# Half of the keys turned by VectorE and DMA instead of TensorE, with the first pieces split finer and two projection steps moved ahead

## Chip, cores, metric

One core of one Trainium2 chip. The metric is device time in microseconds of one execution: the median of three runs before the change is 240.08 us (240.08 to 240.15).

## What is computed

Two layers on a latent array x of 2 batches x 32 rows x 512 columns, each part after a layer norm (no affine) and added to x:

```python
x = x + L0_xattn(ln(x), ctx)      # fake-quantised matmul of x with the context
x = x + L0_attn(ln(x))            # 32 heads of 16
x = x + L0_ffn(ln(x))             # routed experts and a shared one
x = x + L1_xattn(ln(x), ctx, mask)
x = x + L1_attn(ln(x))            # attention over heads
x = x + L1_ffn(ln(x))             # a matmul and low-rank updates

# L1_xattn
q = rmsnorm(x @ Wq.T)             # 32 heads of 128
k = rmsnorm(ctx @ Wk.T)           # 8 heads of 128, 512 positions per batch
v = ctx @ Wv.T
scores = q @ k.T / sqrt(128) + mask
out = softmax(scores) @ v @ Wo.T
```

The keys and values of the fourth part depend on the context alone. Their projection (1024 rows x 512 by 512 x 2048) is the largest matmul of the kernel.

## The kernel before

It is written instruction by instruction, each engine with its own program, and the engines meet at semaphores only. The program of TensorE (PE) sets the order of the work.

**K/V as filler.** The projection of K and V is cut into 32 units (128 context rows x 512 output columns) of 4 steps, so 128 steps in all. A step is one 128-row piece of the contraction and three matmuls, because both operands are split into a high and a low float32r part: high x high, high x low, low x high (line 372). Units 0 to 7 are the first half of V, 8 to 23 are K (keys 0 to 15, of which 8 to 15 are the second half of the heads), 24 to 31 the rest of V. The table `FILL` says how many of these steps stand at each named place of the program of PE, between the matmuls of the first three parts, so that PE has work while the other engines compute. Whatever is left stands in `rest`, ahead of the attention. `fill(name)` is the loop on PE (line 348), and `evac(name)` is its answer on ACT, DVE and POOL: what each does for the units that end within that place.

**What a K unit costs after its matmuls.** ACT copies it from PSUM into one of three buffers `kn` (line 1130) and squares it by heads (line 1138). POOL makes the reciprocal root (line 1337). DVE scales the rows (line 776). Then PE turns it with four 128x128 transposes through PSUM bank 2 (line 381, placed by `turned(n)` after step n = 4u + 13 of its unit), and ACT copies bank 2 into `kT` (line 1121).

**The first matmuls.** `PIECES` are the parts of context and weights in the order in which they are loaded, on the queues of SP and ACT. For each piece ACT makes the high part by a rounding copy (line 1154), and DVE the low part by a subtraction (line 786). PE warms up on constants (line 429), then does the first step of units 0 to 3 (lines 388 to 396), then `start2` and `start3`. After these it turns the quantised x (line 440), and then come `quant` and `quant2`, whose first step of unit 4 needs the low part of the second context half. That low part is the DVE's next work after the quantised x (lines 859, 860).

**x turned.** At five places PE turns the normalised x (line 410), does a last filler (`ln1`, `ln2b`, `ln3b`), and waits for ACT to copy the result to `xT` (line 1159). ACT's program has `evac("ln2")` ahead of the second copy (lines 1211, 1212).

**Attention (line 650).** In sixteen turns PE makes the scores of unit k (line 657), turns the probabilities of unit k-2 (line 667) and multiplies those of unit k-3 with V (line 676). DVE adds the mask and finds the row bound in one instruction (line 1019), ACT takes the exponent (line 1286), DVE scales the rows (line 1027) and, for an older unit, copies the output (line 1011). ACT copies the turned probabilities (line 1295). The mask is loaded into a buffer of `kn` after the last key is turned (line 327).

## Time and profile before

| | |
|---|---|
| median of 3 runs | 240.08 us |
| the profiled execution, its own time | 240.33 us |
| its span in the trace | 238.4 us |
| PE busy | 230.3 us, 97% |
| PE weight loads (they overlap PE) | 156.2 us, 66% |
| DVE, ACT, POOL busy | 112.6, 114.7, 29.6 us |
| granted TensorE clock, mean | 0.996 |
| DMA moved | 52.86 MB |

The span is what the trace covers of the profiled execution, and 1.93 us lie around it. PE is busy nearly throughout, so the question at each place is whether PE has to wait there, and how many instructions it has.

### The profile page before, as it was taken

The numbers are of one execution on the slowest core, as the hardware profiler recorded it, in microseconds if no ns is written. First come the engines' busy times: TensorE is split into PE (matmuls) and PEld (weight loads), VectorE is DVE, ScalarE is ACT, GpSimd is POOL, SyncE is SP. The second block draws the span as 40 slices with busy tenths as digits, with TensorE's granted clock in tenths as the row PEclk, the third lists the DMA queues.
The fourth block names the chain that finished last, engine by engine and source line by source line (L and its number), as shares of the span: only waits on it lengthen the run. The fifth ranks groups of instructions, "written<-read, shape, count | busy, mean of one in ns | idle before, by whom it ended". The sixth has DMA issues, their size and how long they took to land.

```text
span 238.4 us, 4424 instructions
## 1 busy us (share of the span) xinstructions
PE 230.3 (97%) x1725; PEld 156.2 (66%) x1725; DVE 112.6 (47%) x331; ACT 114.7 (48%) x320; POOL 29.6 (12%) x49
## 2 busy tenths in 40 slices
PE   6999999999999999999999999999999999999993
PEld 5878767778545565633577888875776767755551
DVE  1889816535497410624351420016652626066862
ACT  4579243755742341534488853236575666401210
POOL 1000011234202020331324320000000000000000
PEclk9999999999999999999999999999999999999998
DMA  6999988908799999979940001006999000023000
GB/s 211 371 402 419 418 357 294 410 10 293 301 352 382 425 430 419 422 246 419 411 199 0 0 4 44 0 0 208 397 420 377 14 0 0 3 51 129 5 3 22
DMA packets 12357, 52.86 MB, mean 222 GB/s; under 512 B 1264, under 2 KB 4720, under 8 KB 7344
## 3 DMA queue, kind: packets, MB, share of 16 engines
q1 hardware_dynamic: 11824, 51.72, 56.2%
q10 hardware_dynamic: 512, 0.85, 1.0%
q8 instruction: 14, 0.23, 0.4%
q14 instruction: 7, 0.06, 0.1%
HBM read 52.44 MB, written 0.13 MB: 221 GB/s over the span
## 4 chain that ended last, share of the span: by engine, by line
PE 89%; DVE 3%; ACT 3%; DMA 2%; issue 2%; DVEq 0%; ACTq 0%
PE ps L372 35%; PE ps L676 6%; PE ps L612 6%; PE ps L524 6%; PE ps L657 6%; PE ps L633 5%; PE ps L424 4%; PE ps L574 3%; PE ps L667 3%; PE ps L381 3%; PE ps L401 2%; DMA kT<-in_kv 2%; PE ps L646 2%; PE ps L733 1%; PE ps L476 1%
## 5 line engine op out<-in xcount | busy, mean ns | idle before, releaser
L372 PE MATMUL ps<-wsp,cts 128*128 128x512 f32 x372 | 93.3, 400 | 0.0
L372 PEld LDWEIGHTS ps<-wsp,cts 128*128 128x128 f32 x372 | 67.7, 188 | 16.4 <-issue 2.1
L1019 DVE CUSTOM_DVE_ANT_0 r<-ps,kn 128x512 f32<-128x512 f32 x16 | 11.1, 691 | 29.2 <-PE ps L657 29.2
L776 DVE TENSOR_SCALAR kn<-kn,sc 128x128 f32<-128x128 f32 x64 | 13.9, 279 | 13.8 <-POOL sc L1337 13.7
L1286 ACT ACTIVATE r<-r,sc 128x512 f32<-128x512 f32 x16 | 11.6, 724 | 16.1 <-DVE sc L1019 16.1
L1138 ACT ACTIVATE ksq<-kn 128x128 f32<-128x128 f32 x64 | 19.0, 298 | 0.5
L1143 ACT ACTIVATE V<-ps 128x512 f32<-128x512 f32 x16 | 9.3, 595 | 16.8 <-PE ps L372 16.8
L676 PE MATMUL ps<-r,V 128*128 128x128 f32 x128 | 17.0, 277 | 0.1
L1337 POOL TENSOR_TENSOR sc<-sc 128x4 f32<-128x4 f32 x16 | 16.6, 1039 | 1.3
L657 PE MATMUL ps<-kT,r 128*128 128x512 f32 x32 | 16.5, 602 | 0.0
L676 PEld LDWEIGHTS ps<-r,V 128*128 128x128 f32 x128 | 15.5, 192 | 0.5 <-ACT r L1295 0.5
L1130 ACT ACTIVATE kn<-ps 128x512 f32<-128x512 f32 x16 | 9.5, 595 | 10.5 <-PE ps L372 10.5
L667 PEld LDWEIGHTS ps<-cst,r 128*128 128x128 f32 x64 | 7.8, 141 | 8.8 <-issue 4.6
L1121 ACT ACTIVATE kT<-ps 128x512 f32<-128x512 f32 x16 | 9.4, 589 | 7.0 <-PE ps L381 7.0
L612 PE MATMUL ps<-ring,xT 128*64 128x512 f32 x56 | 12.7, 598 | 0.0
L1363 POOL TENSOR_TENSOR sc<-sc 128x1 f32<-128x1 f32 x2 | 1.1, 554 | 89.5 <-DVE sc L818 89.5
L1138 ACT ACTIVATION_READ_ACCUMULATOR ksq<-kn 128x1 f32 x64 | 12.0, 187 | 0.0
L1333 POOL TENSOR_SCALAR sc<-sc 128x4 f32<-128x4 f32 x16 | 4.2, 265 | 60.1 <-ACT ksq L1138 59.2
L524 PE MATMUL ps<-ring,xT 128*64 128x512 f32 x48 | 11.1, 595 | 0.0
L633 PE MATMUL ps<-ring,lastw 128*64 128x256 f32 x96 | 11.0, 382 | 0.0
L381 PE MATMUL ps<-cst,kn 128*128 128x128 f32 x64 | 9.6, 272 | 0.7 <-ACT kT L1121 0.7
L1295 ACT ACTIVATE r<-ps 128x512 f32<-128x512 f32 x16 | 9.3, 579 | 2.2 <-PE ps L667 2.1
(231 smaller groups left out, 303.2 us busy)
## 6 DMA issues: line engine op xcount, KB each, us to landing
ring<-in_items SPq DMA_DIRECT2D x28, 1024.0 KB, 8.0
lastw<-in_l1w SPq DMA_DIRECT2D x5, 1024.0 KB, 12.0
V<-in_items SPq DMA_DIRECT2D x4, 1024.0 KB, 8.8
kT<-in_kv SPq DMA_DIRECT2D x9, 256.0 KB, 7.1
V<-in_ctx SPq DMA_DIRECT2D x2, 1024.0 KB, 9.9
kT<-in_kv SPq DMA_DIRECT2D x4, 512.0 KB, 9.9
lastw<-in_items SPq DMA_DIRECT2D x2, 1024.0 KB, 7.6
r<-in_fb SPq DMA_DIRECT2D x1, 1408.0 KB, 5.8
```

Of the source, the lines that this page charges most:

```text
L372: mm = pe.matmul(unit_bank(u), a, w, start=(kc == 0 and q == 0), stop=(kc == KC - 1 and q == 2))
L381: mm = pe.transpose(ps[:, 2, P * j:P * j + P], kn[:, ki % 3, P * j:P * j + P], ident)
L524: mm = pe.matmul(ps[T * h:T * h + T, n, :], xT[:, 2 * a + k, :], w[:, k, h, :], start=(a == 0 and k == 0), stop=(a == 1 and k == 1))
L612: mm = pe.matmul(ps[T * h:T * h + T, (3, 4, 6, 7)[m], :], xT[:, 2 * a + k, :], w[:, k, h, :], start=(a == 0 and k == 0), stop=(a == 1 and ...
L633: mm = pe.matmul(halves(7)[h], otx[:, GH * g + j, :], w[:, j, 256 * h:256 * h + 256], start=(g == 0 and j == 0), stop=(g == KVH - 3 and j ...
L657: pe.matmul(bank(SBANKS[k % 3]), qTx[:, g, b, :], kT[:, g, b, :], start=True, stop=True).then_inc(s["sx_done"], 1)
L667: mm = pe.transpose(ps[:, (2, 5)[u % 2], P * j:P * j + P], pb[u % 3][:, P * j:P * j + P], ident)
L676: mm = pe.matmul(ps[:, 3 + u % 2, 0:P], V[:, g // 4, 4 * b + j, HD * (g % 4):HD * (g % 4) + HD], ptb[u % 2][:, P * j:P * j + P], start=(j ...
L776: ins = dve.tensor_scalar(cols, cols, rk[v % 2][:, g:g + 1], None, ALU.mult)
L1138: ins = act.activation(ksq[:, head], kn[:, k % 3, head], ACT.Square, scale=float(HD ** -0.5), accum_out=kms[k % 2][:, g:g + 1])
L1286: act.activation(pb[u % 3], pb[u % 3], ACT.Exp, bias=pmx[:, u:u + 1], scale=-1.0, accum_out=psm[:, u:u + 1]).then_inc(s["pexp_done"], 1)
L1337: pool.tensor_tensor(rk[k % 2], kms[k % 2], nhalf, ALU.pow).then_inc(s["rk_ready"], 1)
```

## The change

- **Keys 8 to 15.** PE turns only keys 0 to 7, and ACT copies only these. For keys 8 to 15 DVE, after scaling the rows, turns the 32x32 blocks of the unit in one instruction, which writes every fourth column of a staging area (line 814 of the new kernel). SP then puts the blocks in their places with 16 DMAs of 64 KB for each batch (`move_keys`): the first batch stages in the other batch's place in `kT`, the second in slot 0 of the ring. The positions within a row of scores come out in another order, so for units 8 to 15 of the attention DVE reads the scores in PSUM with a step of four elements.
- **SP.** The last two loads of the ring ahead of the attention (items 29 and 30) now stand behind the two batches of moves, the mask between the two.
- **First pieces.** The first context and the first weight piece are loaded in halves. DVE makes the high part of the weight halves, ACT that of the context halves, and PE begins with eight matmuls of 256 columns in place of four of 512. The third weight load goes from ACT's queue to SP's. The warm-up is 61 matmuls of 76 columns in place of 33 of 140.
- **Two steps.** `start3` has 8 steps in place of 6, `quant` 2 in place of 4, `quant2` 12 in place of 10, `rest` 45 in place of 47. So from `start3` on, every place holds other steps than before, two further on.
- **Smaller.** DVE makes the low part of the third weight part after the first expert sum. It scales the rows of attention unit 0 ahead of the score of unit 1.

```diff
-FILL = [("start", 4), ("start2", 4), ("start3", 6), ("quant", 4), ("quant2", 10), ("mix", 7), ("mix2", 1), ("ln1", 1), ("heads", 3), ("soft1", 6), ("pv1", 3),
-        ("ln2", 9), ("ln2b", 1), ("route", 0), ("ffn1", 2), ("ffn2", 0), ("ffn3", 3), ("ffn4", 2), ("ln3", 5), ("ln3b", 1), ("q0", 5), ("rest", 47), ("last", 4)]
+FILL = [("start", 4), ("start2", 4), ("start3", 8), ("quant", 2), ("quant2", 12), ("mix", 7), ("mix2", 1), ("ln1", 1), ("heads", 3), ("soft1", 6), ("pv1", 3),
+        ("ln2", 9), ("ln2b", 1), ("route", 0), ("ffn1", 2), ("ffn2", 0), ("ffn3", 3), ("ffn4", 2), ("ln3", 5), ("ln3b", 1), ("q0", 5), ("rest", 45), ("last", 4)]
-WARM = [("first", 33), ("norm4", 5), ("turn4", 3), ("soft2", 9), ("pv2", 1), ("lo", 3), ("move", 2), ("norm5", 5), ("turn5", 3), ("rank", 2)]
+WARM = [("first", 61), ("norm4", 5), ("turn4", 3), ("soft2", 9), ("pv2", 1), ("lo", 3), ("move", 2), ("norm5", 5), ("turn5", 3), ("rank", 2)]
+MOVED = TILES
+MOVES = 16
...
-        PIECES = [((name, 0), 512 * kc, 512) for kc in range(KC) for name in "cw"]
+        PIECES = [((name, 0), 256 * h, 256) for name in "cw" for h in range(2)]
+        PIECES += [((name, 0), 512 * kc, 512) for kc in range(1, KC) for name in "cw"]
...
-        ACT_LOADS = (1, 3, 5)
-        ACT_SPLIT_AFTER = {4: (13,), 18: (16,), 21: (17,)}
-        DVE_SPLIT_AFTER = {14: (14, 15), 18: (16,), 21: (17,)}
+        ACT_LOADS = (2, 3, 5)
+        ACT_SPLIT_AFTER = {4: (15,), 18: (18,), 21: (19,)}
+        DVE_SPLIT_AFTER = {18: (18,), 21: (19,)}
...
+        k_blocks = {2: kT[:, 4:8, 1, :], 3: ring[:, 0, :].rearrange("p (g n) -> p g n", g=4)}
...
         def turned(n):
-            return key_of(n // 4 - 3) if n % 4 == 1 else None
+            k = key_of(n // 4 - 3) if n % 4 == 1 else None
+            return k if k is not None and k < MOVED else None
+        def moved(u):
+            return key_of(u) is not None and key_of(u) >= MOVED
...
+            def move_keys(m):
+                sp.wait_ge(s["k_turned"], 4 * m - 4)
+                b = m - 2
+                for i in range(4):
+                    src = k_blocks[m][S * i:S * i + S].rearrange("p g (j n) -> p j g n", j=4)
+                    for j in range(4):
+                        sp.dma_start(kT[S * j:S * j + S, 4:8, b, P * i:P * i + P], src[:, j])\
+                          .then_inc(s[f"k_in{m}"], 16)
...
-            for i in range(9, ITEMS - 8 + SLOTS):
+            for i in range(9, I_XO + 3):
                 load_item(i)
-            sp.wait_ge(s["kT_psum"], KUNITS)
+            move_keys(2)
+            sp.wait_ge(s["k_turned"], MOVED)
             for g in range(4):
                 sp.dma_start(nmask[S * g:S * g + S, :], mask_d).then_inc(s["mask_in"], 16)
+            sp.wait_ge(s["k_in2"], 16 * MOVES)
+            move_keys(3)
+            sp.wait_ge(s["k_in3"], 16 * MOVES)
+            for i in range(I_XO + 3, ITEMS - 8 + SLOTS):
+                load_item(i)
...
                 chi, clo = (v[:, 0:512] for v in hi_lo["c", 0])
-                pe.wait_ge(s["high_done"], 2)
-                for c in range(4):
-                    pe.matmul(unit_bank(c), chi[:, P * c:P * c + P], whi, start=True, stop=False)
-                wait_low(pe, 0)
+                for h in range(2):
+                    pe.wait_ge(s["w_first"], h + 1)
+                    for c in range(4):
+                        if h == 0 and c % 2 == 0:
+                            pe.wait_ge(s["high_done"], c // 2 + 1)
+                        pe.matmul(unit_bank(c)[:, 256 * h:256 * h + 256], chi[:, P * c:P * c + P], whi[:, 256 * h:256 * h + 256],
+                                  start=(h == 0), stop=False, skip_group_check=True)
                 wait_low(pe, 1)
...
-            warm("first", 7, kn[:, 0, 0:256].bitcast(BF16), 140)
+            warm("first", 7, kn[:, 0, 0:256].bitcast(BF16), 76)
...
-            pe.wait_ge(s["kT_ready"], KUNITS)
+            pe.wait_ge(s["kT_ready"], MOVED)
...
+                    if g == 4:
+                        pe.wait_ge(s[f"k_in{2 + b}"], 16 * MOVES)
...
                         ins.then_inc(s["kn_ready"], 1)
+                        if moved(u - 1):
+                            dve.wait_ge(s["kn_ready"], v + 1)
+                            if v == 12:
+                                dve.wait_ge(s["item_used"], I_XO - 1)
+                            dve.transpose(k_blocks[v // 4].rearrange("p g (j r c) -> p c g j r", c=4, r=S)[:, v % 4],
+                                          kn[:, v % 3, :].rearrange("p (g j r) -> p g j r", j=4, r=S))\
+                               .then_inc(s["k_turned"], 1)
...
-            for i in range(8):
+            for i in range(2, 4):
+                key, lo, n = PIECES[i]
+                dve.wait_ge(s[f"raw_in{i}"], 16)
+                dve.tensor_copy(hi_lo[key][0][:, lo:lo + n], raw[key][:, lo:lo + n]).then_inc(s["w_first"], 1)
+            for key in (("c", 0), ("w", 0)):
...
+                dve.tensor_tensor(low[:, 0:512], raw[key][:, 0:512], hi[:, 0:512].bitcast(F32),
+                                  ALU.subtract).then_inc(s["low_done"], 2)
+            for i in range(4, 10):
                 split(i)
...
             inner(0)
+            split(16)
+            split(17)
             evac("ffn1")
...
             for u in range(NU + 2):
+                if u == 1:
+                    scale_rows(0)
                 if u < NU:
...
-                    dve.tensor_tensor_reduce(pb[u % 3], bank(SBANKS[u % 3]), nmask, 1.0, 3.0e38, ALU.add, ALU.min,
-                                             pmx[:, u:u + 1]).then_inc(s["pmax_ready"], 1)
+                    scores = bank(SBANKS[u % 3])
+                    if u < TILES:
+                        dve.tensor_tensor_reduce(pb[u % 3], scores, nmask, 1.0, 3.0e38, ALU.add, ALU.min,
+                                                 pmx[:, u:u + 1]).then_inc(s["pmax_ready"], 1)
+                    else:
+                        rows = [v.rearrange("p (c n) -> p c n", c=4) for v in (pb[u % 3], nmask)]
+                        dve.tensor_tensor_reduce(rows[0], scores.rearrange("p (n c) -> p c n", c=4), rows[1], 1.0, 3.0e38,
+                                                 ALU.add, ALU.min, pmx[:, u:u + 1]).then_inc(s["pmax_ready"], 1)
...
-                if u >= 1 and u <= NU:
+                if u >= 2 and u <= NU:
+                    scale_rows(u - 1)
...
                         if k >= 3:
-                            act.wait_ge(s["kT_psum"], k - 2)
+                            act.wait_ge(s["kT_psum"], min(k - 2, MOVED))
+                        if k - 3 >= MOVED:
+                            act.wait_ge(s["k_turned"], k - 2 - MOVED)
```

Three places where the order of the instructions changes. In all rows `kn` is the buffer of a K unit, `cts` and `wsp` are the split context and weights of the filler, `ps` is PSUM.

PE ahead of the second copy of x, before: the last filler of `ln2`, the transposes of key 3 (`ps<-cst,kn`), the transposes of x (`ps<-cst,xnw`), `ln2b`, the router.

```order
L372 MATMUL ps<-wsp,cts 128x512 x12
L381 MATMUL ps<-cst,kn 128x128 x4
L410 MATMUL ps<-cst,xnw 128x64 x4
L372 MATMUL ps<-wsp,cts 128x512 x3
L512 MATMUL ps<-rw_t,xT 64x16 x8
```

The same place now:

```order
L407 MATMUL ps<-cst,kn 128x128 x4
L397 MATMUL ps<-wsp,cts 128x512 x6
L440 MATMUL ps<-cst,xnw 128x64 x4
L397 MATMUL ps<-wsp,cts 128x512 x3
L542 MATMUL ps<-rw_t,xT 64x16 x8
```

The transposes of key 3 now come six matmuls earlier, and the last of these six ends unit 14, a K unit.

ACT at the same place, before: copy and squares of a K unit (`kn<-ps`, `ksq,sc<-kn`), the copy of a turned key (`kT<-ps`), the copy of x (`xT<-ps`).

```order
L1130 ACTIVATE kn<-ps 128x512
L1138 ACTIVATE ksq,sc<-kn 128x128 x4
L1121 ACTIVATE kT<-ps 128x4x128
L1159 ACTIVATE xT<-ps 128x256
L1215 ACTIVATE sc<-sc 128x16
```

And now:

```order
L1185 ACTIVATE kT<-ps 128x4x128
L1196 ACTIVATE kn<-ps 128x512
L1204 ACTIVATE ksq,sc<-kn 128x128 x4
L1225 ACTIVATE xT<-ps 128x256
L1281 ACTIVATE sc<-sc 128x16
```

What stands right ahead of the copy of x was the copy of one turned key, and is now the copy and the four squares of unit 14.

PE from the last queries on, before (`ps<-cst,r` are the transposes of queries; from the last row on, transposes and twelve matmuls alternate until key 15):

```order
L372 MATMUL ps<-wsp,cts 128x512 x6
L381 MATMUL ps<-cst,kn 128x128 x4
L372 MATMUL ps<-wsp,cts 128x512 x9
L602 MATMUL ps<-cst,r 128x128 x4
L372 MATMUL ps<-wsp,cts 128x512 x3
L381 MATMUL ps<-cst,kn 128x128 x4
L372 MATMUL ps<-wsp,cts 128x512 x12
```

And now, up to the first scores:

```order
L397 MATMUL ps<-wsp,cts 128x512 x15
L632 MATMUL ps<-cst,r 128x128 x4
L397 MATMUL ps<-wsp,cts 128x512 x135
L689 MATMUL ps<-kT,r 128x512
```

The eight groups of transposes in `rest` are gone, and the filler runs through.

## Rows read from the trace of the kernel before

**Rows 1.** The page, the chain that ended last, by engine.

```profile
PE 89%; DVE 3%; ACT 3%; DMA 2%; issue 2%; DVEq 0%; ACTq 0%
```

**Rows 2.** The chain in order of time, the start: start us, us, what.

```profile
9.02 6.80 PE ps L372 x30
...
16.04 9.97 PE ps L372 x42
26.01 0.98 PE ps L449 x16
```

**Rows 3.** Timeline of 0 to 22 us: start, us, instruction, idle before and releaser.

```profile
1.18 3.59 PE L401 MATMUL ps<-kn 128*128 128x140 bf16 x33 [1.18 <-DVE kn L833]
...
10.40 0.69 DVE L786 TENSOR_TENSOR wsp<-kT,wsp 128x512 fp32r<-128x512 f32 x1 [0.44 <-ACT wsp L1154]
...
16.78 2.50 DVE L786 TENSOR_TENSOR cts<-kT,cts 128x512 fp32r<-128x512 f32 x4
...
17.52 4.44 PEld L372 LDWEIGHTS ps<-wsp,cts 128*128 128x128 f32 x20 [0.33 <-DVE cts L786]
```

**Rows 4.** The chain in order of time, `rest` and the first score.

```profile
129.02 0.43 PE ps L381 x4
...
145.40 12.27 PE ps L372 x54
157.67 0.86 PE ps L657 x2
```

**Rows 5.** Timeline of PE, 116 to 146 us.

```profile
120.39 0.60 PE L602 MATMUL ps<-cst,r 128*128 128x128 f32 x4
...
125.63 0.63 PE L381 MATMUL ps<-cst,kn 128*128 128x128 f32 x4 [0.74 <-ACT kT L1121]
```

**Rows 6.** The chain in order of time, at the second copy of x.

```profile
61.26 0.40 PE ps L410 x4
61.65 0.90 PE ps L372 x3
```

**Rows 7.** Timeline of ACT at the same place.

```profile
59.49 0.60 ACT L1130 ACTIVATE kn<-ps 128x512 f32<-128x512 f32 x1 [0.78 <-PE ps L372]
...
61.31 0.58 ACT L1121 ACTIVATE kT<-ps 128x512 f32<-128x512 f32 x1
61.79 0.38 ACT L1159 ACTIVATE xT<-ps 128x256 f32<-128x256 f32 x1
```

**Rows 8.** Timeline of 146 to 180 us, the first units of the attention.

```profile
162.20 0.69 DVE L1019 CUSTOM_DVE_ANT_0 r<-ps,kn 128x512 f32<-128x512 f32 x1 [2.78 <-PE ps L657]
...
163.01 0.49 DVE L1027 TENSOR_SCALAR r<-r,sc 128x512 f32<-128x512 f32 x1
...
163.41 0.68 DVE L1019 CUSTOM_DVE_ANT_0 r<-ps,kn 128x512 f32<-128x512 f32 x1
...
165.49 1.16 PE L676 MATMUL ps<-r,V 128*128 128x128 f32 x8
```

**Rows 9.** Lines 1019, 900 and 1048: duration ns min/median/max, first and last start, forms.

```profile
L1019 DVE CUSTOM_DVE_ANT_0 r<-ps,kn x16: 684/692/693, 158.7 to 199.2; 128x512 f32<-128x512 f32 x16
...
L900 DVE STREAM_TRANSPOSE r<-r x1: 711/711/711, 47.1 to 47.1; 128x512 f32<-128x512 f32 x1
...
L1048 DVE STREAM_TRANSPOSE r<-r x2: 1058/1058/1059, 216.7 to 218.4; 128x512 f32<-128x512 f32 x2
```

**Rows 10.** Timeline of 146 to 180 us, DVE in one steady turn of the attention.

```profile
169.73 0.69 DVE L1019 CUSTOM_DVE_ANT_0 r<-ps,kn 128x512 f32<-128x512 f32 x1 [0.69 <-PE ps L657]
...
170.94 0.28 DVE L1011 COPY lastw<-ps 128x128 f32<-128x128 f32 x1
...
171.92 0.69 DVE L1019 CUSTOM_DVE_ANT_0 r<-ps,kn 128x512 f32<-128x512 f32 x1 [0.70 <-PE ps L657]
```

**Rows 11.** SP's timeline and the page's DMA issues (KB each, us to landing): the mask.

```profile
145.43 1.73 SPq L327 DMA_DIRECT2D kn<-in_mask  x4
...
kn<-in_mask SPq DMA_DIRECT2D x4, 64.0 KB, 1.8
```

More of the change, by code:

```diff
@@ L290, in load_raw @@
                 if key == ("w", 2):
-                    wait_low(sp, 11)
+                    wait_low(sp, 13)
                 if key == ("w", 3):
@@ L295, in load_raw @@
                   .then_inc(s[f"raw_in{i}"], 16)
-            for i in range(8):
+            def move_keys(m):
[6 more added lines that the diff above has]
+                          .then_inc(s[f"k_in{m}"], 16)
+            for i in range(10):
                 load_raw(i)
@@ L303, in _ @@
                 if b == 0:
-                    for i in range(8, 12):
+                    for i in range(10, 14):
                         load_raw(i)
-            load_raw(12)
-            load_raw(13)
+            load_raw(14)
+            load_raw(15)
             load_item(0)
@@ L314, in _ @@
                 if i == 6:
-                    load_raw(14)
-                    load_raw(15)
+                    load_raw(16)
+                    load_raw(17)
                 if i == 8:
@@ L363, in fill @@
                     if u == 0:
-                        wait_low(pe, 2 * kc + 1)
+                        wait_low(pe, 2 * kc + 3)
                     if u == 4:
-                        wait_low(pe, 8 + kc)
+                        wait_low(pe, 10 + kc)
                     if kc == 0 and tile == 0 and part:
-                        wait_low(pe, 11 + 2 * part)
+                        wait_low(pe, 13 + 2 * part)
                     hi, lo = (v[:, 512 * kc:512 * kc + 512] for v in hi_lo["w", part])
@@ L371, in fill @@
                     for q, (a, w) in enumerate(((chi, hi), (chi, lo), (clo, hi))):
-                        mm = pe.matmul(unit_bank(u), a, w, start=(kc == 0 and q == 0), stop=(kc == KC - 1 and q == 2))
+                        mm = pe.matmul(unit_bank(u), a, w, start=(kc == 0 and q == 0), stop=(kc == KC - 1 and q == 2),
+                                       skip_group_check=(u < 4))
                     if kc == KC - 1:
@@ L387, in first_products @@
                 chi, clo = (v[:, 0:512] for v in hi_lo["c", 0])
-                pe.wait_ge(s["high_done"], 2)
-                for c in range(4):
-                    pe.matmul(unit_bank(c), chi[:, P * c:P * c + P], whi, start=True, stop=False)
-                wait_low(pe, 0)
-                for c in range(4):
-                    pe.matmul(unit_bank(c), clo[:, P * c:P * c + P], whi, start=False, stop=False)
+                for h in range(2):
[5 more added lines that the diff above has]
+                                  start=(h == 0), stop=False, skip_group_check=True)
                 wait_low(pe, 1)
                 for c in range(4):
-                    pe.matmul(unit_bank(c), chi[:, P * c:P * c + P], wlo, start=False, stop=False)
+                    pe.matmul(unit_bank(c), clo[:, P * c:P * c + P], whi, start=False, stop=False, skip_group_check=True)
+                wait_low(pe, 3)
+                for c in range(4):
+                    pe.matmul(unit_bank(c), chi[:, P * c:P * c + P], wlo, start=False, stop=False, skip_group_check=True)
             def warm(name, n, src=None, width=512):
@@ L783, in split @@
                 key, lo, n = PIECES[i]
-                dve.wait_ge(s["high_done"], i + 1)
+                dve.wait_ge(s["high_done"], i - 1)
                 hi, low = hi_lo[key]
@@ L835, in _ @@
             dve.memset(onesb, 1.0).then_inc(s["const_ready"], 1)
-            for i in range(8):
+            for i in range(2, 4):
[3 more added lines that the diff above has]
+            for key in (("c", 0), ("w", 0)):
+                if key[0] == "c":
+                    dve.wait_ge(s["high_done"], 2)
+                else:
+                    dve.wait_ge(s["w_first"], 2)
+                hi, low = hi_lo[key]
+                dve.tensor_tensor(low[:, 0:512], raw[key][:, 0:512], hi[:, 0:512].bitcast(F32),
+                                  ALU.subtract).then_inc(s["low_done"], 2)
+            for i in range(4, 10):
                 split(i)
@@ L858, in _ @@
             link(dve.tensor_scalar(row, row, off2[0:T, :], None, ALU.mult))
-            for i in range(8, 12):
+            for i in range(10, 14):
                 split(i)
@@ L1167, in _ @@
             act.activation(sc[:, 256:257], nhalf[:, 0:1], ACT.Copy)
-            for i in range(8):
+            for i in (0, 1, 4, 5, 6, 7, 8, 9):
                 split(i)
@@ L1177, in _ @@
             affine(0)
-            for i in range(8, 12):
+            for i in range(10, 14):
                 split(i)
@@ L1184, in _ @@
             evac("quant")
-            split(12)
+            split(14)
             affine(1)
@@ L1215, in _ @@
             act.activation(re, lg, ACT.Exp, bias=rz[:, 0:1], accum_out=rz[:, 1:2]).then_inc(s["re_done"], 1)
-            split(14)
-            split(15)
+            split(16)
+            split(17)
             def copy_hT(n, dst, w):
```

21 lines of the change are left out of this document (11 added, 10 removed).

## Prediction

> **What bounds the kernel.** I read the chain that ended last first. PE holds 89% of it [rows 1], so time is saved only where PE has fewer instructions or waits less, and anything else is free until PE waits for it. Then I read this chain in order of time and, where the change touches it, the timeline: the start [rows 2, 3], the long filler `rest` [rows 4, 5], the second copy of x [rows 6, 7] and the attention [rows 8 to 10]. The price of a filler matmul comes from `rest`: 54 in 12.27 us [rows 4], 0.2272 us each, so a step of three is 0.68 us and a unit of twelve 2.73.
>
> **The change, part by part.**
>
> *The eight groups of transposes.* From 129.02 to 145.40 the chain holds six groups and five units [rows 4]: 16.38 us less 5 x 2.73 = 13.63 leaves 2.75, so 0.458 us a group and 3.67 for eight. The second group is dearer: PE sat idle 0.74 us until ACT had copied the key before it, and the group took 0.63 in place of 0.43 [rows 4, 5]. That is another 0.94, and both go, since PE no longer waits for that copy. As a check on the whole: the last query transposes end at 120.39 + 0.60 = 120.99 [rows 5], and the first score starts at 157.67 [rows 4]. Of these 36.68 us, 47 steps are 141 x 0.2272 = 32.04, and 4.64 are transposes and wait. I take **4.64 off**; the other sum, 4.61, agrees.
>
> What is late next in `rest`? A K unit costs ACT 61.31 - 59.49 = 1.82 us [rows 7], less than the 2.73 of PE, and ACT is rid of a copy of 0.58 [rows 7] for each of these eight keys. DVE gains a transposition of 128x512. With a plain write that takes 0.71 us, with a stepped one 1.06 [rows 9]; the new one writes with a step, so I take 1.06. Three `kn` buffers give the chain of one key three units, 8.2 us. The tightest point is the last weight part, whose low half DVE makes between two of the new transpositions; by my schedule it is ready some 0.7 us before PE asks for it. Bounds: 0 to 0.9, taken as 0.
>
> *The second copy of x.* This is the cost I see. In `ln2` the last filler step now ends unit 14, a K unit, and ACT's program has that unit's copy and squares ahead of the copy of x. Before, only the copy of a turned key stood there. Count from the end of that step. ACT needs 1.82 for the unit and 0.38 for x [rows 7], 2.2 in all. PE needs 0.40 for the transposes of x and 0.90 for the last filler [rows 6], 1.30, and then waits for x: 0.9 us, and 0.1 more for the signal and the weight load. **1.0 on.** Before, x was there at 61.79 + 0.38 = 62.17 [rows 7], and PE came at 61.65 + 0.90 = 62.55 [rows 6]: 0.38 to spare. At the other two copies a K unit also comes ahead of x, but earlier. At the first it ends two steps before the transposes of x, so PE takes 1.36 + 1.30 = 2.66 against 2.2; at the third one step before, and a group of transposes follows: 0.68 + 1.30 + 0.46 = 2.44. Both fit, the third by 0.2. Bounds of the term: 0, if ACT were to get there sooner, and 1.3.
>
> *The start.* PE's first products gain from halves, but I book almost nothing. Unit 4 needs the low part of the second context half, DVE's work at 16.78; the first of four ends near 17.4, and PE's weight load for unit 4 came at 17.52 after 0.33 of waiting [rows 3]. Now PE has 36 matmuls from 9.02 on in place of 30 [rows 2], 8.18 us, and the 0.22 of the quantised x (16.04 less 9.02 + 6.80): it arrives at 17.42 with the old start, and near 16.4 if the first products come a microsecond earlier. Either way it then waits for DVE, and unit 4 starts where it started before. The two steps moved ahead therefore fill time that an earlier start would only have left idle. From the load at 17.52 and its 0.2 us, 42 matmuls end at 27.3; before, the next work began at 26.01 [rows 2], and six more matmuls would have made it 27.4. **0.1 off.** What moves this is DVE's own chain. It had 0.44 of waiting at 10.40 [rows 3] and now has two roundings of 256 columns more, which no row shows; as half of a 0.69 subtraction [rows 3] each they are 0.7. So the term lies between 0.5 off and 0.3 on. The warm-up has as many columns as before (61 x 76 and 33 x 140). If it is columns that cost, it ends as now, near 4.8. If each matmul costs what one of the 33 does, 3.59 / 33 = 0.109 [rows 3], it ends near 7.8, twelve first products make it 10.5, unit 4 would start at 18.9 and 1.2 us would be lost. I take the columns, since at 140 columns it is not shown that anything else sets the pace, and keep 1.2 for the range.
>
> *The first attention units.* DVE scaled unit 0 at 163.01, between the mask of unit 1 (162.20 to 162.89) and that of unit 2 at 163.41 [rows 8]. ACT's exponent of unit 2 follows that, then the copy that PE's first product with V at 165.49 awaits [rows 8]. With unit 0 scaled earlier, unit 2 can start up to 0.52 sooner; its score ends in between, so I take **0.35 off**, bounds 0 and 0.52.
>
> *Scores read with a step.* From unit 8 on, DVE reads PSUM with a step of four elements. No row has that. The contiguous form takes 0.692, and the only pair that differs by a step is the transposition, 1.058 to 0.711, a factor 1.49 [rows 9]; that makes 1.03, or 0.34 more. In a steady turn DVE works from 169.73 to 170.94 + 0.28 = 171.22, and the next turn starts at 171.92 [rows 10]: 1.49 of 2.19 us, 0.70 free. So 0.34 is hidden, and I take 0. It shows only above 0.692 + 0.70 = 1.39 us, and then for up to eight units.
>
> A rule speaks against this part. The Trainium skill, "Advanced Engine Details and Errata", section Memory Cachelines, gives PSUM lines of 8 bytes, two fp32 values, and says that an access that is not contiguous slows matmuls significantly. A step of 16 bytes takes a new line for each element; as an estimate from that page, twice the lines and twice the time are 1.38 us, just inside the 0.70, and the sum stays 236.0; a larger slowing is the second rival below. No row here shows such a read.
>
> *The moves.* Sixteen DMAs a batch at 1.73 / 4 = 0.43 us of SP each, 6.9 us, and 1.8 to land [rows 11]. From the last K unit to the first score PE has 28 steps, 19.1 us. The last key is turned some 5 us into this (1.82 on ACT, 1.06 for the transposition, scaling and POOL between, my estimate), the mask follows, and lands near 9; the second batch is down near 16, and only the ninth unit needs it. The two ring loads behind it are wanted later still. Cost 0. If this cover went, the first mask would be what waits, behind SP's moves.
>
> **Sum.** 4.64 + 0.1 + 0.35 - 1.0 = 4.1 off the profiled execution's 240.33, so 236.2. The median of the runs lies 0.25 below that execution, so **236.0 us**.
>
> **Rivals.**
> - *The copy of x is not late* (ACT ahead of my count): 235.0. For it, the term is a difference of 2.2 and 1.3 on one engine's order; against it, nothing lies between them that could hide it.
> - *The stepped read is dear, and the kernel slower.* Place: DVE's mask of units 8 to 15. Price: eight times what it takes above 1.39 us. It eats the 4.1 us at 1.39 + 4.1 / 8 = 1.90 us, 2.75 times the contiguous form, and beyond that the kernel is slower than before; at three times, 2.08, it is 236.0 + 5.5 = 241.5. Against it, the factor 1.49 of the nearest pair. Between 1.39 and 1.90 it is 236 to 240.
> - *Another wait comes into `rest`* in place of the one at 125: ACT's table load, or the low half of the last weights late behind the transpositions. 0.9 on, 237.0.
> - *The warm-up ends late*: 1.2 on, 237.2.
> - *The removed transposes were not what set the pace*, and the time stays at 240. Against it, the chain runs through all eight of them.
>
> **How the numbers follow.** My forecast 0.70; copy of x not late 0.08; read somewhat dear 0.05, dear enough to be slower 0.03; another wait 0.06; warm-up 0.06; no change 0.02. The range takes in 235.0 and the first two cases on the other side, 237.0 and 237.2, with the bounds of start and first units (0.6 off, 0.3 on) around: 234.9 to 237.6. Left out are the dear reads and no change, 0.10, and the ends of the rest. About 0.2%, 0.5 us, can be told from no change: faster 0.95, same 0.02, slower 0.03.
>
> **What would show it.** Right: no key transposes on PE after `ln3b`; filler without a gap from the last query transposes to the first score, 135 matmuls in 30.7 us; about 1 us of PE idle ahead of the router, released by ACT's copy of x; PE waiting 0.1 to 1.1 us for DVE at unit 4, with unit 4 at about 17.7; the mask of units 8 to 15 below 1.39 us. Wrong: PE idle in `rest`, a unit 4 that starts a microsecond earlier or later, units 8 to 15 longer than 2.19 us a turn, or PE waiting for moved keys or the mask.

## The result and the profile after

The changed kernel takes 238.27 us in the median (five runs, 237.15 to 238.57); before took 240.08. The ratio is 0.9913, 95% interval 0.9885 to 0.9941. It is faster, but 2.3 us slower than the forecast of 236.0 and above the range. The profiled execution took 238.27 us, its span is 236.5. Below, three of the twelve runs of e1 (243.08 to 243.39 us, over 1.5% above its fastest) are left out of its median and range.

The start is where it differs from the prediction. The chain that ended last, in order of time (start us, us, what):

```profile
0.73 0.39 SPq L303
...
3.53 8.02 DMA kT<-in_kv
11.55 0.02 issue
11.57 0.64 ACT wsp L1220
...
18.62 0.70 DVE cts L825
...
19.36 9.81 PE ps L397 x42
29.17 0.98 PE ps L479 x16
```

The fourth weight piece is complete at 11.55. ACT rounds it, DVE makes its low part, then x is quantised, and the low part of the second context half, which PE needs for unit 4, starts at 18.62 instead of 16.78 [rows 3]. Unit 4 starts at 19.36 (forecast about 17.7), and the next work on PE at 29.17. Before, that work began at 26.01 [rows 2]; six matmuls more make it 27.37, so 1.80 us were lost.

The timelines of PE and of ACT in the same stretch (start, us, instruction, idle before and releaser):

```profile
5.03 1.81 PE L419 MATMUL ps<-wsp,cts 128*128 128x256 f32 x8
...
10.23 8.45 PE L397 MATMUL ps<-wsp,cts 128*128 128x512 f32 x36 [1.56 <-DVE wsp L825]
...
19.36 9.81 PE L397 MATMUL ps<-wsp,cts 128*128 128x512 f32 x42 [0.47 <-DVE cts L825]
```

```profile
4.66 0.42 ACT L1220 ACTIVATE cts<-kT 128x256 fp32r<-128x256 f32 x1 [0.72 <-DMA kT<-in_kv]
8.21 0.63 ACT L1220 ACTIVATE cts<-kT 128x512 fp32r<-128x512 f32 x1 [3.13 <-DMA kT<-in_kv]
```

PE does begin a microsecond earlier, at 5.03 instead of 6.01. But ACT then waits 3.13 us for the second context piece, the first one behind the halves, so PE comes to its 36 filler matmuls 1.2 us later than before (10.23 for 9.02 [rows 2]).

The other places, again in the chain: the second copy of x, `rest`, and the first units of the attention.

```profile
64.50 0.61 ACT kn L1196
65.11 0.02 issue
65.13 1.28 ACT ksq L1204 x8
66.41 0.28 ACT xT L1225
66.69 0.04 issue
66.73 0.64 PE ps L542 x16
...
124.81 0.44 PE ps L632 x4
125.25 30.68 PE ps L397 x135
155.93 0.86 PE ps L689 x2
...
163.49 1.16 PE ps L708 x8
```

ACT's copy and squares of unit 14 now stand ahead of its copy of x; PE waits for the latter 1.0 us in all, as the list of PE's waits has it (us in total, times, longest):

```profile
PE ps L542 <- ACT xT L1225: 1.0, 1, 1.0
```

In `rest` 135 matmuls take 30.68 us without a gap, where rows 4 and 5 had transposes and a wait. From the last query transposes to the first score that is 36.68 us before and 30.68 now; 1.36 of the difference are the six matmuls that now stand earlier, and 4.64 remain. From the first score to the first product with V it is 7.56 us, before 7.82 [rows 4, 8].

What the trace of before could not show, by line (duration ns min/median/max, first and last start): the stepped read of PSUM (L1086, units 8 to 15), the contiguous one (L1082) and the new transposition.

```profile
L1086 DVE CUSTOM_DVE_ANT_0 r<-ps,kn x8: 691/692/692, 174.3 to 197.2; 128x512 f32<-128x512 f32 x8
...
L1082 DVE CUSTOM_DVE_ANT_0 r<-ps,kn x8: 691/692/692, 157.0 to 172.1; 128x512 f32<-128x512 f32 x8
...
L814 DVE STREAM_TRANSPOSE kT<-kn x4: 1102/1108/1117, 103.6 to 132.1; 128x512 f32<-128x512 f32 x4
```

The step costs nothing here, and the transposition takes 1.11 us (1.06 was assumed). SP's timeline shows the moves and the mask between them:

```profile
133.21 10.39 SPq L313 DMA_DIRECT2D kT<-kT  x16
143.65 1.98 SPq L347 DMA_DIRECT2D kn<-in_mask  x4
145.75 10.73 SPq L313 DMA_DIRECT2D kT<-ring  x16
```

A batch takes SP 10.4 us (estimated 6.9), the mask is issued by 145.63, ten microseconds ahead of the first score, and PE waits for neither.

### The profile page after: what moved, and what is told of

Read it like the earlier page. It is cut to its first block, busy times and chain, and to the rows that moved or that the text cites. A ratio compares the mean times of both kernels' runs of the same rounds, so it can differ in the third digit from the quotient of the medians.

```text
span 236.5 us, 4460 instructions
## 1 busy us (share of the span) xinstructions
PE 227.6 (96%) x1725; PEld 154.1 (65%) x1725; DVE 121.8 (51%) x341; ACT 109.9 (46%) x312; POOL 29.8 (13%) x49
## 4 chain that ended last, share of the span: by engine, by line
PE 85%; DVE 5%; DMA 3%; ACT 3%; SPq 1%; issue 1%; POOL 0%; DVEq 0%; ACTq 0%; POOLq 0%
PE ps L397 33%; PE ps L708 6%; PE ps L642 6%; PE ps L554 6%; PE ps L689 6%; PE ps L663 5%; PE ps L454 4%; DMA kT<-in_kv 3%; PE ps L604 3%; PE ps L699 2%; PE ps L431 2%; PE ps L676 2%; PE ps L407 1%; SPq L303 1%; PE ps L632 1%
## 5 line engine op out<-in xcount | busy, mean ns | idle before, releaser
L397 PE MATMUL ps<-wsp,cts 128*128 128x512 f32 x372 | 91.3, 398 | 2.0 <-DVE wsp L825 1.6
L1403 POOL TENSOR_TENSOR sc<-sc 128x4 f32<-128x4 f32 x16 | 16.8, 1048 | 1.3
L1082 DVE CUSTOM_DVE_ANT_0 r<-ps,kn 128x512 f32<-128x512 f32 x8 | 5.5, 692 | 14.6 <-PE ps L689 14.6
L1086 DVE CUSTOM_DVE_ANT_0 r<-ps,kn 128x512 f32<-128x512 f32 x8 | 5.5, 692 | 13.2 <-PE ps L689 13.2
L699 PE MATMUL ps<-cst,r 128*128 128x128 f32 x64 | 9.8, 275 | 0.2
```

Source lines behind the costliest of these rows:

```text
L397: mm = pe.matmul(unit_bank(u), a, w, start=(kc == 0 and q == 0), stop=(kc == KC - 1 and q == 2), skip_group_check=(u < 4))
L699: mm = pe.transpose(ps[:, (2, 5)[u % 2], P * j:P * j + P], pb[u % 3][:, P * j:P * j + P], ident)
L1403: pool.tensor_tensor(rk[k % 2], kms[k % 2], nhalf, ALU.pow).then_inc(s["rk_ready"], 1)
```

## The experiments

Times are medians. Four groups of runs (e1 to e4, e5 to e8, e9 to e12, e13 to e16) had one chip each and shared its runs of the kernel before (240.01, 240.18, 239.89 and 240.24 us).

### Where in the start

**e1, the start of before in the new kernel.** Pieces, queues, first products, warm-up and high parts as in before:

```diff
-        PIECES = [((name, 0), 256 * h, 256) for name in "cw" for h in range(2)]
-        PIECES += [((name, 0), 512 * kc, 512) for kc in range(1, KC) for name in "cw"]
+        PIECES = [((name, 0), 512 * kc, 512) for kc in range(KC) for name in "cw"]
...
-        ACT_LOADS = (2, 3, 5)
+        ACT_LOADS = (1, 3, 5)
...
-            warm("first", 7, kn[:, 0, 0:256].bitcast(BF16), 76)
+            warm("first", 7, kn[:, 0, 0:256].bitcast(BF16), 140)
```

> The new kernel with the start of before: whole first pieces, the third weight load on ACT's queue, 33 matmuls of 140 columns, all high parts by ACT. The keys by VectorE and DMA, the two steps moved ahead and the rest stay. Theory: the whole miss is the start, where the pieces after the halves land 2 us late and VectorE passes this on to unit 4. Then unit 4 begins at 17.7 us and the time is 236.3 us (235.9 to 236.7), the forecast. Rival: the two steps themselves make unit 4 late (36 matmuls ahead of it in place of 30, ACT's and VectorE's programs in another order), or the miss lies elsewhere: unit 4 at 19 or later, 238.3 us as now.

Measured 240.31 us (239.20 to 242.07), ratio to before 1.001 (0.9979 to 1.0041), far above the 236.3 expected. Unit 4 was at 17.43 (17.7 expected), yet the kernel was slower than the new one, by something at the other end of the program; it is taken up below.

**e2, the third weight load back on ACT's queue.**

```diff
-        ACT_LOADS = (2, 3, 5)
+        ACT_LOADS = (2, 3, 5, 7)
```

> The new kernel with only the third weight load put back on ACT's queue. Queue theory: with two queues in use the DMA moves 360 to 410 GB/s of these 2 KB rows and with one some 300, so the load that went to SP's queue is what makes the pieces late: nearly all of the 2 us comes back, 236.5 us, unit 4 below 18. Rival, small pieces: the halves, rows of 1 KB, leave a hole in the transfers at 4 us; then no change, 238.3 us, unit 4 at 19.4.

Measured 238.03 us (237.26 to 239.50), ratio to before 0.9893 (0.9855 to 0.9931). The second context piece still landed late (8.28). Unit 4 began at 20.54 in the profiled run, in which PE also lost its clock for a while: behind a wait of 2.58 us the granted clock was 0.50 from 12 to 14 us, and the 36 matmuls took 10.07 us, for 8.45 in the new kernel. The queue theory falls by the landing and by the median.

**e3, the first pieces loaded whole, the arithmetic in halves.**

```diff
-                if i in ACT_LOADS:
+                if i in ACT_LOADS or i in (1, 3):
                     return
                 key, lo, n = PIECES[i]
+                n = 512 if i == 0 else n
```

and the same on ACT's queue; all that waited for a half waits for the whole.

> The new kernel with the arithmetic on halves kept, but the first context and the first weight piece loaded whole; the third weight load stays on SP's queue. Small-pieces theory: the hole at 4 us goes and the second context piece lands near 6 in place of 8.2; first products start near 6 and unit 4 near 17.8; 236.4 us. Queue theory: the pieces stay late, unit 4 near 19.4, 238.3 us. If each theory holds half, both this and the run before give 237.3.

Measured 236.66 us (236.12 to 236.91), ratio 0.9837 (0.9804 to 0.9869). Its chain:

```profile
3.33 6.05 DMA kT<-in_kv
...
17.20 9.82 PE ps L398 x42
27.02 0.98 PE ps L480 x16
```

The fourth weight piece is complete at 9.38 and unit 4 starts at 17.20. With the halves kept as arithmetic and gone as loads, the late landing is gone: it comes with the loads, and the arithmetic costs nothing that this run shows. How much time it is worth is another matter, as the new kernel had been measured on another chip (e11, e15 and e16 below).

**e4, the new start alone in the kernel before.** The same edits as e1, the other way round, on before.

> The kernel before with nothing but the new start (halves, the moved weight load, two high parts by VectorE, 61 matmuls of 76 columns). Theory of late landings: unit 4 waits for VectorE until 19.2, 1.5 us or more later than before, and the kernel is slower than before: 241.7 us (241.3 to 242). Rival, that the two moved steps are what makes unit 4 late: 240.1 or a little less. Rival, that the spread of 1.4 us between runs of the new kernel comes from the start: then this kernel has it too.

Measured 242.00 us (240.94 to 243.67), ratio 1.0063 (1.0033 to 1.0093): slower than before, as expected. Its runs also spread widely; what makes them spread is not shown.

**e7, halves of 64 rows of 2 KB** in place of 128 rows of 1 KB:

```diff
+                rows, cols = slice(0, P), slice(lo, lo + n)
+                if i < 4:
+                    rows, cols = slice(T * (i % 2), T * (i % 2) + T), slice(0, 512)
...
```

> The new kernel with the first pieces still loaded by two DMAs of 128 KB each, but cut by partitions (64 rows of 2 KB) in place of columns (128 rows of 1 KB); the arithmetic in halves waits for both. If it is the rows of 1 KB that make the next pieces late: 236.7 us as with whole loads. If it is the number of DMAs, one more per operand ahead of the next piece on its queue: late as now, 238.3 us.

Measured 238.61 us (237.68 to 240.32). Not the length of the rows, then: the second context piece is complete at 8.54, 1.49 us after the median of its shares. But part of the loss is its own. The first products wait for both halves and begin at 6.93, and in the profiled run (239.90) 0.9 us more than in the new kernel lie between PE's last matmul and the end.

**e12, only the weight in halves,** the context whole (`n = 512 if i == 0 else n` on SP alone).

> The new kernel with only the first context piece loaded whole; the first weight piece still in halves. If every extra DMA ahead of the next piece on its queue costs, half of the loss comes back: 237.4 us. If only the context's halves hurt, which stand on the queue that carries all later pieces: 236.7 us. If only the weight's: 238.3 us.

Measured 237.63 us (236.61 to 239.88), against 237.30 for the unchanged kernel on that chip (e11): no gain in time that the spread would show (in the profiled runs PE's work behind unit 4 starts at 27.75 here and at 28.02 there). But ACT's timeline shows what the halves delay:

```profile
5.53 0.63 ACT L1221 ACTIVATE cts<-kT 128x512 fp32r<-128x512 f32 x1 [0.78 <-DMA kT<-in_kv]
7.52 0.63 ACT L1221 ACTIVATE wsp<-kT 128x512 fp32r<-128x512 f32 x1 [1.36 <-DMA kT<-in_kv]
```

The second context piece, behind a whole load on SP's queue, is there by 5.50; the second weight piece, behind the two halves on ACT's, only at 7.50 (6.27 before).

**e13, quarters:** each half loaded by two DMAs.

```diff
+                parts = 2 if i < 4 else 1
+                for a in range(parts):
+                    cols = slice(lo + n // parts * a, lo + n // parts * (a + 1))
...
```

> The new kernel with its first pieces loaded by twice as many DMAs: each half by two of 64 KB (128 rows of 512 B), eight in all ahead of the second pieces; the arithmetic stays in halves. Theory: each load is cut over 16 DMA engines and complete with the last of them; the more small loads stand ahead, the further the engines drift apart (last landing of the second context piece 8.19 us against a median of 5.7 in the new kernel, 5.89 against 5.5 with whole loads), so the pieces behind come later still: unit 4 near 20.5, 239.3 us. Rival: the loss is that of the second DMA alone and does not grow: as the new kernel, 237.3 to 238.3.

Measured 237.59 us (237.32 to 237.99), the unchanged kernel 237.42 beside it. The loss does not grow with the number of small loads, as the rival had it.

**e11 and e15, the new kernel again, on two further chips, and e16, e3 again beside e15.** No edits.

> The new kernel once more, unchanged, on the same chip as the other three. 238.3 us, 237.1 to 238.6, unit 4 at 19.4 and the next work at 29.2. If it comes out at 236.5 or below, the 2 us of its start are a matter of the chip and not of the halves.

> The new kernel unchanged, beside the other three on the same chip: 238.27 and 237.3 us in the two measurements so far. 237 to 238.5.

> The run e3 (whole first loads) unchanged, on the same chip as the new kernel, to size the loss to the halves: 236.7 us, 0.6 to 1.9 below the new kernel. Rival: on one chip the two are within 0.3 us, and what e3 showed was the chip.

e11: 237.30 us (237.04 to 237.65). e15: 237.42 (236.96 to 239.62). e16: 237.05 (236.63 to 239.61). The first two are in the ranges expected, though unit 4 came at 18.21 and 20.63 for the 19.4 expected of e11; e16 lies between its two readings. So the medians on one chip are only 0.4 us apart, within their spread, and the loss of 1.8 us in the run first profiled is one draw of several.

The traces show that the difference lies in the start alone. From the start of PE's next work behind unit 4 (the 16 matmuls with the quantised x) to the end of the profiled execution it is 209.10 us in the new kernel as first profiled (238.27 less 29.17), 209.11 in e11, 209.15 in e15, and with whole loads 209.10 both in e3 (236.12 less 27.02) and in e16 (236.63 less 27.53), on different chips.

What is drawn is the landing of loads. A load increments its semaphore in sixteen shares and is complete with the last. These are the landings of the second context piece (first, median, last of sixteen), the end of the fourth weight piece, the end of the first load into `V` (1 MB of the context, which ACT and DVE quantise there), and the start of unit 4, us from the span's start:

```
                        2nd context piece     4th weight   V       unit 4
before                  5.04  5.50  5.93       9.71       13.09   about 17.7
e3, whole               4.85  5.48  5.89       9.38       12.72   17.20
e16, whole again        4.83  5.51  5.91       9.01       14.15   17.70
e12, weight halved      5.01  5.19  5.50      10.04       13.66   17.86
e11, new kernel         4.41  5.64  6.93      10.40       13.93   18.21
e14, old steps          4.34  5.68  6.89      10.17       15.35   18.90
e13, quarters           5.58  6.03  7.70      11.16       14.48   18.97
new kernel, first       4.66  5.73  8.19      11.55       15.24   19.36
e15, new kernel         4.68  5.82  7.50      11.64       15.19   20.63
```

The medians of the second context piece hardly differ. Its last share comes 1.2 to 2.5 us after the median in all eight profiled kernels with the context in halves or quarters, and 0.2 to 0.5 after it in all ten with the context whole; the pieces behind inherit it. The fourth weight piece is complete at 10.17 to 12.26 in the eight, and at 9.01 to 9.89 in the nine with both operands whole.

Two loads can set unit 4. In e3, e12, e11, e13 and the new kernel's first profile it starts 7.81 or 7.82 us after the fourth weight piece; that is the chain of DVE in between. In e16 and e14 it starts 3.55 us after the load into `V`: ACT has to work on that before it makes the high part of the second context half, which DVE's low part needs. The chain of e16:

```profile
4.97 9.18 DMA V<-in_ctx
...
14.24 2.10 ACT V L1241
16.34 0.52 ACT cts L1221
...
17.70 9.83 PE ps L398 x42
```

This load, too, draws: in e3 its last share comes 0.3 us after its median, in e16 1.7, both with whole first pieces.

In e15 unit 4 starts 8.99 us after the fourth weight piece, because PE also lost its clock. It waited 2.37 us for the low part of the second weight piece, up to 10.41, and the windows (stretch, length, busy us of PE, PEld, DVE, ACT, POOL, granted clock, DMA share, GB/s) show the lower level, 1.2 GHz, right behind:

```profile
10.00:12.00 2.00, 1.59 (x7) 1.27 (x8) 1.92 (x4) 1.64 (x4) 0.00 (x0) 0.95 1.02 336
12.00:15.00 3.00, 3.00 (x9) 2.32 (x8) 2.65 (x13) 0.30 (x1) 0.06 (x1) 0.50 1.01 390
15.00:20.00 5.00, 5.00 (x23) 4.16 (x22) 4.24 (x10) 4.72 (x7) 0.48 (x1) 0.98 1.03 413
```

The 36 matmuls took 10.07 us there and 8.45 in the first profile: 1.6 us more.

### The length of PE's program

e1 had lost its time between 216 and 226 us, among short matmuls. PE's timeline there:

```profile
219.51 0.61 PE L425 MATMUL ps<-cst 128*128 128x512 bf16 x2 [0.42 <-issue]
...
223.06 0.24 PE L740 MATMUL ps<-kn,r 32*32 32x17 f32 x4 [1.31 <-issue]
223.24 1.46 PE L425 MATMUL ps<-cst 128*128 128x512 bf16 x3
```

No semaphore ended these gaps, and then the clock was at half:

```profile
223.00:227.00 4.00, 3.94 (x47) 1.44 (x48) 2.15 (x8) 0.38 (x1) 0.00 (x0) 0.57 0.02 4
```

From PE's work behind unit 4 to the end e1 takes 212.31 us, for 209.10 in the new kernel. The new kernel has as many matmuls on PE as before: 32 transposes fewer, 28 warm-ups and four first products more. e1 has 32 fewer.

**e5, e1 with 65 warm-up matmuls of 71 columns** for 33 of 140.

> The kernel of the run e1 (the new kernel with the start of before) with 65 warm-up matmuls of 71 columns in place of 33 of 140: as many columns, 4615 for 4620, and 32 matmuls more in PE's program, so that everything behind them stands where it stands in the new kernel and in before. Theory: e1 was slow not by its start but because its program was 32 matmuls shorter, so that PE waited for its own code among the short matmuls of the last attention (gaps of 0.42 and 1.31 us that no semaphore ended, then a clock of half for 3.4 us). Then 236.3 us (235.9 to 236.9), spread below 1 us, no such gap, unit 4 at 17.4. Rival, something else of the old start does it: 239 to 243 us again.

Measured 238.25 us (237.48 to 239.11), between the theory's range and the rival's. The gaps are gone, as the same stretch shows:

```profile
220.73 0.74 PE L740 MATMUL ps<-kn,r 32*32 32x17 f32 x64
221.41 0.82 PE L425 MATMUL ps<-cst 128*128 128x512 bf16 x3
```

Its span is 234.7 us, but its time 237.48, and 2.78 lie around the span where e3 has 1.82. The trace has a fetch of 16 KB of code (the page's q8, "instruction") at 236.5, after the last matmul; in e3 the last one is at 228.0. In two of its six runs, though, 1.8 us lie around spans of 236.5 and 237.3, so the end is not the whole of its loss.

**e10, 67 matmuls of 69 columns,** since its first products have three waits fewer than the new ones.

> The run e5 with 67 warm-up matmuls of 69 columns in place of 65 of 71, to make up for the three waits that its first products have less than the new kernel's. In e5 the profiled time is 2.78 us above the span, in the other runs 1.8, and PE's last piece of code was fetched after its last matmul. Theory: that last fetch is what the end waits for; with the code moved on a little the time is again 1.8 us above the span: 236.5 us (236.1 to 237). Rival: the end does not hang on this, 238.2 us as e5.

Measured 236.73 us (236.04 to 236.92), span 235.0 in a run of 236.84, so 1.84 around it; the last fetch is at 228.7. That is as the theory had it.

**e8, the reverse: e3 with 29 warm-up matmuls of 160 columns,** 32 fewer.

> The run e3 with 29 warm-up matmuls of 160 columns in place of 61 of 76: 4640 columns for 4636, and 32 matmuls fewer in PE's program. Theory of PE's code: the gaps of e1 come back in the last attention, 1.5 to 3 us, and the spread between runs: 238 to 240 us, up to 242. Rival: the count of matmuls does not matter, 236.7 us.

Measured 239.60 us (238.10 to 241.44), 2.9 above e3, which ran on another chip. In the profiled runs e8 takes 211.73 us from PE's work behind unit 4 to the end, e3 209.10. The gaps are back at the same matmuls:

```profile
219.87 0.81 PE L432 MATMUL ps<-cst 128*128 128x512 bf16 x3 [1.02 <-issue]
...
223.70 0.24 PE L747 MATMUL ps<-kn,r 32*32 32x17 f32 x4 [1.39 <-issue]
```

So the number of PE's instructions ahead of a stretch of short matmuls is worth some 3 us here (2.6 in e8, 3.2 in e1), with no change in the work. That it is code arriving late is inferred from the fetches (in e8 at 217.2 and 221.1, each 1.2 us long, so that both gaps end 1.4 to 1.5 us after a fetch does); the traces do not name what PE waits for, and e3, without these gaps, has fetches at 217.7 and 221.3 as well. e4, with 32 matmuls more than before, also has a code fetch behind its last instruction, at 241.9, and 2.26 us around its span; that one is of 8 KB on another queue (q14), and its last of 16 KB on q8 is at 232.4.

### The two steps and the keys

**e9, the keys alone:** the old start as in e10 and the step table of before, with the smaller edits kept.

```diff
-FILL = [("start", 4), ("start2", 4), ("start3", 8), ("quant", 2), ("quant2", 12), ...
+FILL = [("start", 4), ("start2", 4), ("start3", 6), ("quant", 4), ("quant2", 10), ...
```

> The kernel before with the keys turned by VectorE and DMA and the smaller edits, but its own start and its own step table; 67 warm-up matmuls of 69 columns (4623 for 4620) so that PE's program has about the length of before. Theory: the transposes and their wait are worth 4.64 us and the first attention units 0.3, and nothing is added: 235.1 to 235.5 us in the profiled run, 235.1 to 236.1 for the median. Rival, the transposes were worth less than their sum: 237 us or more.

Measured 235.66 us (235.44 to 235.71), ratio 0.9798 (0.9760 to 0.9836): the lowest median of all, inside the range expected (its profiled run, 235.71, is 0.2 above its own) and 1.6 us below the new kernel on the same chip. e10 differs from it only by the two steps and takes 1.07 more. The waits of e10 (us in total, times, longest) name the copy of x, for which e9 has none:

```profile
PE ps L536 <- ACT xT L1207: 1.0, 1, 1.0
```

**e6, e3 with the step table of before.**

> The run e3 (whole first loads, arithmetic in halves) with the step table of before: 6, 4, 10 and 47 in place of 8, 2, 12 and 45. Theory: the second copy of x is again ahead of unit 14, the 1.0 us of waiting at the router goes, and the two steps only change when they are done: 235.7 us (235.4 to 236.1). Rival: the idle time at unit 4 grows by what the two steps filled, up to 1.4 us: 236.7 or more.

Measured 236.05 us (235.57 to 236.70), 0.35 above the point expected and inside its range; no wait for the copy of x.

**e14, the new kernel with the step table of before.**

> The new kernel with the step table of before (the halves stay): the fourth corner beside e9 (old start, old steps), e10 (old start, new steps) and the new kernel. Theory: the two steps cost 1.0 by the copy of x and the halves 0.6 to 1.9 by the landings, and the two add up: 1.0 below the new kernel on the same chip, 236.3 to 237.3. Rival: the two steps pay for the halves (they fill the idle time at unit 4), so without them the new kernel is no faster: 237.3 to 238.3.

Measured 237.06 us (236.24 to 238.27) against 237.42: in the theory's range, but only 0.36 lower for the 1.0 expected, and the spread is too wide to separate the two. The trace tells more. Unit 4 waited 0.91 us for DVE, but 36 filler matmuls stand ahead of unit 4 with either table (30 and 6 in e14), so this is not a wait that the two steps would have filled. DVE waited for ACT, and ACT for the load into `V`, complete only at 15.35 (13.93 in e11). From PE's work behind unit 4 to the end e14 takes 209.52 us, with six matmuls more than e11 (1.36) for its 209.11. So 0.95 is gained there. In the profiled run the later load took nearly all of it back, with unit 4 at 18.90 for 18.21 and 0.22 us more of waiting ahead of the next work.

## Why the prediction was wrong

- **The start is the step that failed.** It was put as 0.1 off, with bounds of 0.5 off and 0.3 on, from DVE's low part at 16.78 in the trace of before. I counted what the halves add on DVE and PE and left the landing times of all later pieces where they were ("unit 4 starts where it started before"). In the profiled run the fourth weight piece landed 1.84 us later, DVE's low part came at 18.62, and the term was 1.8 on. With the first pieces loaded whole (e3, e16) the next work came at 27.02 and 27.53, about the 27.3 of the sum: its working on DVE and PE held, and the landings are what it lacked. Over the three profiled runs of the unchanged kernel unit 4 came at 18.21, 19.36 and 20.63, and even the first of these is 0.6 on (next work at 28.02 for 27.37). So the step was wrong on every chip, but it was in part luck how far: the medians of e11 and e15, 237.30 and 237.42, lie inside the stated range, the first one does not. My sign for being wrong, "a unit 4 that starts a microsecond earlier or later", is what was seen; the wait for DVE at unit 4, which I had named as a sign for being right (0.1 to 1.1 us, measured 0.47), said nothing, because DVE was as late as PE. One reading in this step was wrong too: the two steps moved ahead cannot fill time at unit 4, as 36 filler matmuls stand ahead of it with either table. In the sum this changed nothing.
- **The eight groups of transposes, 4.64 off:** right. `rest` has no transposes and no wait, and 4.64 us are gone between the last query transposes and the first score. e9, with the keys and little else, took 235.71 us in its profiled run, 4.62 below that of before; the first attention units are in that, and the start differs as well.
- **The second copy of x, 1.0 on:** right, 1.0 us of waiting in the new kernel, and 1.07 between e9 and e10.
- **The first attention units, 0.35 off:** 0.26 by the trace.
- **Stepped scores, moves, `rest`, each 0:** right that they cost nothing, though the moves took SP 10.4 us a batch for 6.9. The stepped read takes 0.692 us, as does the contiguous one. The Trainium skill, "Advanced Engine Details and Errata", section Memory Cachelines, gives PSUM lines of 8 bytes and says that access patterns that are not contiguous slow matmuls significantly. Carried over to this read of VectorE it gave the prediction's estimate of twice the time, 1.38 us, and the measurement decides against that.
- **The warm-up by its columns:** nearly right: it ended at 5.2, where the columns gave 4.8 and the number of matmuls 7.8. But the number matters in another way, which I had not seen: with 33 of 140 the program would have been 28 matmuls shorter, and at 32 shorter e1 and e8 lost 3.2 and 2.6 us.
- **From the profiled execution to the median:** I took 0.25 off, as in before. Here the profiled execution is the median.

By these, 236.24 for the profiled execution, with 1.9 more for the start and 0.1 more for the attention, makes 238.2; it took 238.27.

**Open.** Why the shares of a load drift apart behind two loads of half the size, and not behind one whole one, is not settled: the queue (e2), the length of the rows (e7) and the number of small loads (e13) were tried, and none explains it. Nor is it known what makes the drift 1.2 us in one run and 2.5 in another, or why the load into `V` drifts in some runs with whole first pieces too. What PE waits for in the gaps of e1 and e8 is inferred, not shown.

## What to carry to other kernels

Before splitting a first load so that work can begin sooner, look at which later load is waited for last, and put its landing, the last share of it, into the sum; here a product that began 1 us sooner bought nothing, since unit 4 hung on the fourth weight piece, or on the load into `V`. Where instructions are removed from an engine that later runs many short ones, change the count apart from the work (fewer, wider warm-ups against more, narrower ones), or a gain and a loss of microseconds are mixed. And a table that moves steps should be read against every copy that shares an engine with the unit that a step ends.

## What the hardware showed that was not expected

- On SP's queue the second context piece's last share landed 1.2 to 2.5 us after its median share behind a first piece in two loads of 128 KB or four of 64; behind one of 256 KB, 0.2 to 0.5. From 4 to 10 us the DMA moved 289 GB/s in the new kernel, 358 in before and 370 in e3. The Trainium skill, "Perfetto Trace Analysis", section DMA Optimizations, says that splitting DMAs may let some start sooner, and may let the whole finish sooner where the DMA engines are generally idle. The first part agrees (the first half of the context was complete at 3.40, the whole piece at 4.78 before). The condition of the second does not hold here, as the DMA share of that stretch was 0.93 (1.07 before), and the fourth weight piece was complete later, at 11.55 for 9.71.
- 32 matmuls more or fewer in PE's program, with the same columns streamed, moved gaps of 0.4 to 1.4 us into and out of a stretch of short matmuls 200 us later, and up to 1 us behind the last one.
- Sixteen moves of 64 KB between parts of SBUF take SP 0.65 us each (10.39 for 16); the mask's loads of 64 KB take 0.50 (1.98 for four).
